# Four reorderings in a two-layer gated cross-attention kernel: a key copy before a rounding, waits by chunk, another order in the last slot, one pair of ScalarE steps swapped

**Trace summary.** The page is one execution under the profiler, slowest core; times in us unless marked ns, Lnnn a source line. Parts: engine busy times, 40 slices in busy tenths (PEclk is TensorE's granted clock), DMA queues, the critical chain, the costliest instruction groups (busy, mean ns, idle before and its releaser), DMA issues.

```text
span 1697.1 us, 30970 instructions
## 1 busy us (share of the span) xinstructions
PE 1669.0 (98%) x10269; PEld 1480.3 (87%) x10269; DVE 1190.9 (70%) x2245; ACT 1000.8 (59%) x2540; POOL 600.7 (35%) x584
## 2 busy tenths in 40 slices
PE   8999999999999999999999999999999999999998
PEld 7999999999888888888887788888888888888886
DVE  6444446576787787777878877767676767677676
ACT  5344434345767667677676665666656665666563
POOL 2322223210434444434434533333333333333343
PEclk9999999999999999999999999999999999999999
DMA  6444444544333333333322010201020111111001
GB/s 229 169 148 173 148 148 148 190 164 147 106 103 100 109 116 96 121 99 112 113 94 106 26 60 26 63 20 52 25 62 22 49 37 49 34 37 40 14 7 50
DMA packets 80591, 153.31 MB, mean 90 GB/s; under 512 B 6544, under 2 KB 58128, under 8 KB 76944
## 3 DMA queue, kind: packets, MB, share of 16 engines
q1 hardware_dynamic: 80528, 152.50, 26.7%
HBM read 108.43 MB, written 44.04 MB: 90 GB/s over the span
## 4 chain that ended last, share of the span: by engine, by line
PE 84%; DVE 9%; ACT 4%; issue 3%; DMA 1%; POOL 1%; DVEq 0%; SPq 0%; ACTq 0%; POOLq 0%
PE bank L2091 21%; PE bank L2038 15%; PE bank L2040 14%; PE bank L2039 14%; PE bank L2268 6%; PE bank L2487 3%; PE bank L2304 2%; PE bank L2226 2%; PE bank L2386 2%; PE bank L2513 2%; DVE wl L1538 1%; PE bank L2214 1%; DVE sc L1546 1%; DVE residual L1553 1%; DVE residual L1555 1%
## 5 line engine op out<-in xcount | busy, mean ns | idle before, releaser
L2038 PE MATMUL bank<-w_hi,xt_hi 128*128 (+2 forms) x512 | 178.0, 348 | 0.8 <-DVE qt_lo L1945 0.8
L748 POOL TENSOR_TENSOR p<-p,rn 128x512 f32<-128x512 f32 x128 | 133.1, 1041 | 122.3 <-DVE rn L1917 119.1
L2040 PE MATMUL bank<-w_hi,xt_lo 128*128 (+2 forms) x512 | 172.6, 337 | 0.0
L2039 PE MATMUL bank<-w_lo,xt_hi 128*128 (+2 forms) x512 | 171.3, 335 | 0.0
L691 POOL TENSOR_TENSOR pr<-pr,rn 128x512 f32<-128x512 f32 x64 | 67.5, 1055 | 291.4 <-DVE rn L1563 291.4
L1204 ACT ACTIVATE p<-bank,nb,q_r 128x256 f32<-128x256 f32 x256 | 141.0, 561 | 4.7 <-DVE nb L1912 2.1
L610 POOL TENSOR_TENSOR q_r<-q_ms,half 128x4 f32<-128x4 f32 x64 | 64.4, 1007 | 192.2 <-DVE q_ms L1891 192.2
L1049 ACT ACTIVATE pr<-sc,nmax 128x128 f32<-128x128 f32 x256 | 99.9, 391 | 39.9 <-DVE nmax L1548 39.5
L2038 PE MATMUL bank<-w0o_hi,ot_hi 128*128 128x512 f32 x256 | 105.4, 412 | 5.0 <-DVE residual L1555 4.5
L610 POOL TENSOR_TENSOR k_r<-k_ms,half 128x2 f32<-128x2 f32 x64 | 56.8, 888 | 147.8 <-DVE k_ms L1870 147.8
L2038 PE MATMUL bank<-w_hi,ot_hi 128*128 (+1 forms) x256 | 106.1, 414 | 1.9 <-DVE ot_lo L1933 1.9
(11 more groups left out here) (293 smaller groups left out, 5605.5 us busy)
## 6 DMA issues: line engine op xcount, KB each, us to landing
stage<-w SPq DMA_DIRECT2D x35, 512.0 KB, 3.3
keys_of_layer<-kout SPq DMA_DIRECT2D x16, 1024.0 KB, 4.5
values_of_layer<-vout SPq DMA_DIRECT2D x16, 1024.0 KB, 5.2
kt<-keys_of_layer SPq DMA_DIRECT2D x64, 256.0 KB, 3.4
vs<-values_of_layer SPq DMA_DIRECT2D x64, 256.0 KB, 2.8
vraw<-wv SPq DMA_DIRECT2D x10, 1024.0 KB, 6.7
kraw<-wk SPq DMA_DIRECT2D x16, 512.0 KB, 5.4
stage0o<-w SPq DMA_DIRECT2D x16, 512.0 KB, 3.3
```

The lines of the kernel that those rows point to most:

```text
L748: pool.tensor_tensor(p1[:, half_p:half_p + 2, :], p1[:, half_p:half_p + 2, :], rn1[:, half_p:half_p + 2].unsqueeze(2).to_broadcast([P, 2, ...
L2038: nc.tensor.matmul(out_ap, l_hi, r_hi, start=(c == 0), stop=False)
L2039: nc.tensor.matmul(out_ap, l_hi, r_lo, start=False, stop=False)
L2040: op = nc.tensor.matmul(out_ap, l_lo, r_hi, start=False, stop=(c == n - 1))
```

**Starting point.**

| | us |
|---|---|
| median of 3 runs (lowest, highest) | 1698.21 (1696.67, 1699.2) |
| profiled execution, its own time | 1699.0 |
| profiled execution, span | 1697.1 |
| TensorE busy | 1669.0 (98%) |
| VectorE busy | 1190.9 (70%) |
| ScalarE busy | 1000.8 (59%) |
| GpSimd busy | 600.7 (35%) |

**Reference program.**

```python
x = x + tanh(g_xattn[0]) * L0_xattn(layernorm(x), ctx, mask, ...)   # 32 heads of 128, rmsnorm, position bias, masked softmax
x = x + tanh(g_ffn[0])   * L0_ffn(layernorm(x), ...)                # rows with norm > 64 take the 8-bit table, others the 4-bit one
x = x + tanh(g_xattn[1]) * L1_xattn(layernorm(x), ctx, ...)         # 32 query heads, 8 key/value heads, keys of ctx and of x, rms-normed q and k
x = x + tanh(g_ffn[1])   * (layernorm(x) @ L1_ffn_weight + bias)
```

**Change tried.** Four orders of work are changed; no operation is added or removed. In the first key job, ScalarE copies product 6 before it rounds the summed value weights. The first layer's feed-forward matmuls of tile 0 wait for each chunk of the remainder weights instead of for all four before the start. In the last slot of layer 1 TensorE transposes the probabilities first, then transposes the rows of tile 0, and multiplies tile 0 with the feed-forward weights after the attention output instead of before the scores; ScalarE and VectorE swap two steps to fit.

```diff
@@ ScalarE, projections(0)
+                    part2(s, 2)
                     act.wait_ge(vsum_done, 4)
                     act.wait_ge(product_done, 8)
                     nc.scalar.activation(vw_hi[:, S2:S4 + 1, :, :], vraw[:, S2:S4 + 1, :, :], ACT.Copy).then_inc(vw_hi_done, 1)
-                    part2(s, 2)
@@ ScalarE, slot1
+                if not (first and j == 0):
+                    probabilities_hi(i)
                 if last and j == BODY - 1:
                     transposed_hi(3, 0)
-                if not (first and j == 0):
-                    probabilities_hi(i)
@@ VectorE, slot1
                 if last and j == BODY - 1:
+                    probabilities_lo(i)
                     transposed_lo(3, 0)
-                    probabilities_lo(i)
@@ TensorE, ffn
                 for k, (x_part, w_part, c) in enumerate(terms):
+                    if phase_no == 1 and b == 0 and k % 3 == 0:
+                        pe.wait_ge(fw_lo_done, c + 1)
@@ TensorE, before low_ffn(0)
-            pe.wait_ge(fw_lo_done, C)
             low_ffn(0)
@@ TensorE, slot1
-                if last and j == BODY - 1:
-
-                    pe.wait_ge(kt1_lo_done, U)
-                    transpose_rows(3, 0)
                 if not (first and j < 1):
...
                     transposed_probabilities1(i)
                 if ahead:
                     queries((j + 1) % B, other if j == BODY - 1 else own, i + 2)
                 if last and j == BODY - 1:
-                    pe.wait_ge(fw_hi_done, 2 * C)
-                    pe.wait_ge(qt1_lo_done, U)
-                    last_ffn(0)
+
+                    pe.wait_ge(kt1_lo_done, U)
+                    transpose_rows(3, 0)
...
                 if last and j == BODY - 1:
+                    pe.wait_ge(fw_hi_done, 2 * C)
+                    pe.wait_ge(qt1_lo_done, U)
+                    last_ffn(0)
                     transpose_rows(3, 1)
```

**Effect.** Run time stayed within half a per cent, down by 0.35%.

| | before | after |
|---|---|---|
| median of 7 runs, us | 1699.20 | 1693.56 |
| lowest to highest, us | 1696.67 to 1701.06 | 1692.08 to 1694.55 |
| ratio, 95% interval | | 0.9965, 0.9955 to 0.9975 |
| profiled execution, span, us | 1697.1 | 1690.2 |
| TensorE busy, us | 1669.0 | 1669.2 |

The changed kernel is 0.35% faster: 5.6 us by the medians, 4.2 to 7.6 us by the interval. The profiled pair lies 6.9 us apart. TensorE does the same work in the same time; what went is idle time.

A forecast was written before the change was run, and what follows sets the result against it. TensorE is busy for 98% of the span, so only its waits and the low clock after them can be won: 3.9 + 1.6 + 1.7 = 7.2 us, 0.4%, to 1691.0 us, in 1688.8 to 1695.0.

The forecast's parts named there:

- The copy ahead of the rounding: First key job: the 3.05 us TensorE gap goes, plus 1.7 us of low clock; 4.7 us together, less 0.8 us.
- Given back in the projection loop: After the first key job: 0.8 us taken off, for work paced by transfers and GpSimd and copies possibly late.
- The clock behind the first gap: First key job: granted clock 0.60 over 4.3 us should stay at 1.0 without the idle time, giving 1.7 us.
- Waits by chunk: Feed-forward's first matmul: its whole 1.61 us wait for all four remainder chunks goes, giving 1.6 us.
- The last slot: Last slot: of waits of 2.1 us in all, the first two are hidden, output projection still waits; 1.7 us.
- The other side: Projection loops: early TensorE hits transfers, idles with clock down, loses 4.7 and 3.6 us; VectorE eats later gains: 1698.5 us.

**Why the prediction was nearly right, and which terms were off.**

**What made the kernel faster.** TensorE does the same work, but waits less in three places. The lead is how much earlier the same matmul starts than in the profile of the kernel before. The largest part comes in the first key job: with the key copy ahead of the rounding the idle time of 3.05 us and the low clock behind it went, a lead of 4.9 us in the changed kernel's profile, of which 1.5 us went again in two of the four profiles with this order; the waits by chunk took the lead from 5.10 to 6.81 us, of which 0.2 went again; the new last slot took it from 5.10 to 6.92 us. The whole change was timed at 5.6 us less (1699.20 to 1693.56 us, interval 4.2 to 7.6). Timed step by step: 2.3 us less with the key copy alone (1696.75 against 1699.08 us, ratio 0.9982, 0.9973 to 0.9991), 4.9 with the waits by chunk added (1694.17 us), 5.6 with the last slot as well; and 3.9 us less with the last slot alone (1695.43 against 1699.32 us). The intervals of these times overlap, so the price of each part is read from the profiles.

The forecast was 7.2 us less and 1691.0 us. Direction and mechanism held, and the time lay inside the range, 2.6 us above the forecast (1.0 of these is the kernel before, which came out at 1699.2 in more runs instead of 1698.2).

**The copy ahead of the rounding: mechanism right, size off.** The forecast was 3.05 us of idle time and 1.7 us of low clock behind it, 4.7, less 0.8 given back later, a figure that no row gave: 3.9 us. In the profiles the first sum is right, 4.9 us (3.2 at product 5 and 1.7 more by 45 us). In the profile of the key copy alone, 1.5 us of it went in the projection loop and 1.1 in layer 1, which left 2.3 us at the end, as was timed; the interval of that time, 1.5 to 4.6 us, still holds 3.9.

- *Given back in the projection loop: 0.8 forecast, 1.5 measured where it happens and nothing where it does not.* With the key copy alone the lead fell from 4.9 to 3.4 us in a new wait of 1.25 us at 53 us; with the waits by chunk added, it fell again from 4.5 to 3.1 us. GpSimd's sum of value weights feeds a rounding of ScalarE, and a copy that TensorE needs stood behind that rounding. With this copy put ahead of the rounding, the sum was just as late (2.43 us long, rounding at 51.5 us), and TensorE did not wait there. The lead was 4.7 us at 60 us and 4.2 at 70 us, behind a new wait of 0.3 us, and the kernel took 1692.03 us. It is the same fault as the one that the change mends, one loop further on. The prediction had named transfers and GpSimd as what sets the pace there, and both did: the chain of sums starts when the transfer of the value weights lands, at 44.7 and 45.0 us in the profiles with the wait and at 43.7 and 44.0 in those without. The changed kernel's own profiled execution had no such wait, which is one reason why it looks better (6.9 us) than the timed runs (5.6).
- *The clock behind the first gap: 1.7 us forecast, not far off on average.* It differs from execution to execution. The kernel with the old order here and only the last slot changed waited 2.67 us in its profile and had a granted clock of 1.00 behind it, where the kernel before had 0.60 behind 3.05 us. One profile was taken for all executions, which was a risk; the mean granted clock of every timed execution shows how it came out. A profile with one low stretch has a mean of 0.999 and one with none has 1.000.

| executions at a mean granted clock of | 1.000 | 0.999 | 0.998 | 0.997 |
|---|---|---|---|---|
| kernel before | 6 | 11 | 11 | 7 |
| only the last slot changed | 4 | 3 | 2 | 0 |
| first gap filled with idle transposes | 6 | 5 | 0 | 0 |
| key copy alone | 2 | 9 | 0 | 0 |
| key copy and waits by chunk | 3 | 2 | 0 | 0 |
| changed kernel | 1 | 6 | 0 | 0 |
| changed kernel, one more copy put ahead | 3 | 2 | 0 | 0 |
| changed kernel, layer 1's wait filled | 5 | 0 | 0 | 0 |

The executions of the kernel before took 1697.2, 1698.8, 1699.7 and 1701.3 us on average in the four columns, so 0.001 of mean clock is worth some 1.4 us. Only kernels with the first gap have executions under 0.999: 20 of 44, against none of 44. Filling the gap with idle transposes raised the mean of the means from 0.9985 to 0.9995. By an estimate from these numbers that is 1.4 us, and 1.1 when the 0.3 us by which the transposes delay the next product are taken off; the medians show 1.2, which the interval (0.9985 to 1.0003) does not tell from nothing. For the changed kernel the mean is 0.9991, so by the same estimate about 0.8 of the 5.6 us is clock, and the rest idle time. In which places the second and third low stretch of an execution lie, no profile shows.

**Not foreseen: the clock in layer 1.** The forecast had nothing there. TensorE waits about 2.2 us in layer 1's second slot in both kernels. In the changed kernel's profile the granted clock was then 0.51 over 2.8 us, and the lead fell from 6.6 to 5.1 us; in the profile before it stayed at 1.00. Among the seven profiles with this wait three had the low clock behind it (waits of 2.18 to 2.24 us) and four did not (2.19 to 2.25 us). The order of work alone does not decide it: the kernel with the key copy and the waits by chunk has the changed kernel's order up to there, and its clock stayed at 1.00. Whether the change makes it more frequent is not settled: it fell in three of four profiles with the key copy first and in none of three without. The Trainium skill, "TensorE: Matmul & The Clock Gate", section "What's actually happening", says that the chip's watch over TensorE's activity runs freely and does not start anew with a kernel. By that rule, the same wait falls differently in different executions, and the seven profiles agree.

**Waits by chunk: right.** The first matmul of layer 0's feed-forward part had waited for all four chunks of the remainder weights. Forecast 1.6 us, measured 1.7 in two profiles. The four remainder chunks of VectorE come fast enough that no wait is left (the first matmul starts straight behind the transposes). 0.2 us went again ahead of the third tile.

**The last slot: right in the profiles.** Forecast 1.7 of 2.1 us of waits, measured 1.8 as lead in the changed kernel and 1.8 with the last slot alone. The time of the last slot alone, 3.9 us less (1.9 to 5.3), is more than this; part of it is luck with the clock, as the table shows, and at the same mean clock it was 2.0 to 2.7 us faster. The two waits of 0.53 and 0.63 us went, and the one for VectorE's remainder stayed in part, 0.35 us instead of 0.97, for the reason given: row statistics and maxima stand ahead of it on VectorE.

**The other side** (TensorE runs into the transfers of the projection loops, falls idle with the clock down and gives back 4.7 us and 3.6 more, while the later gains are eaten: 1698.5 us) had a true core, but the held-up copy costs 1.5 us and not 8, GpSimd's sum came last and the transfer stood behind it, and the clock stayed up there. Its sum was also wrong: 3.6 us lost and no later gain make 1701.8 us, and 1698.5 comes out only with the later 3.3 us kept.

What stays open: how often the low clock comes at each place, and how often the wait in the projection loop does. Both bear on the difference between the timed 5.6 us and the 6.9 us of the profiled pair; the runs do not divide it.

**What to carry to other kernels.**

An engine that works in order should not have a copy that the bottleneck needs behind a step that waits for a third engine; and where one such place is mended, look for the next one of the same kind, whose slack may be smaller than the lead just won. A low granted clock behind a short gap in one profile may be chance: compare the mean granted clock of all timed executions before it is priced, and compare times at the same mean clock. Follow the lead of one matmul over another kernel's from place to place; it shows gains given back that the sum of the busy and idle times hides.

**What the runs showed of the hardware that was not expected.**

- TensorE's clock fell to its lower level (1.2 of 2.4 GHz) behind a wait of 2.2 us in three of seven profiles and stayed at the upper one in four; behind the first gap it fell after 3.05 us and stayed after 2.67. One fall cost 1.0 to 1.7 us of lead. Where the wait was filled with transposes of no use, it stayed up in both profiles.
- Executions of one kernel differ in how much low clock they have: the mean granted clock of the kernel before was 1.000 in 6 of 35 executions and 0.997 in 7, and those took 1697.2 and 1701.3 us on average.
- A sum of GpSimd (128x512, both inputs in SBUF) took 1.3 us, or 2.4 us when a subtraction of VectorE with two inputs in SBUF had started shortly ahead of it; when GpSimd was first, VectorE's took 2.4 instead of 1.7 us. A difference of 0.7 us in their starts decides whether TensorE waits 1.2 us later on. The Trainium skill, "SBUF — State Buffer", section "SBUF: two separate sides", says that the two engines share a port pair, and that of a VectorE operation with two SBUF inputs and a GpSimd operation that reads SBUF the one that starts first keeps it for its whole instruction; the pair of timelines agrees.
